# Two heads in turns beside the graph rows, one row per two tiles

**Profile.** One profiled execution on the slowest core, in us unless ns is written; L12 is line 12 of the kernel. 1 busy time (PEld: TensorE's weight loads), 2 busy tenths in 40 slices (PEclk: granted clock), 3 DMA queues, 4 the chain that ended last, 5 costly groups with the idle time before them and its releaser, 6 DMA issues.

```text
span 4640.0 us, 54979 instructions
## 1 busy us (share of the span) xinstructions
PE 2818.2 (61%) x14056; PEld 2100.2 (45%) x14056; DVE 3395.2 (73%) x12237; ACT 1871.2 (40%) x4101; POOL 3289.9 (71%) x3340
## 2 busy tenths in 40 slices
PE   4566666764667356754667356754667356754577
PEld 3545555543455234543455234543455234543455
DVE  4887776586777677776778677876778677877774
ACT  3555555542345233532345224532345124532344
POOL 0776655577777777777777777777777777777774
PEclk8777788876789668976789678976789578976789
DMA  2554343233333333333333333333333333333332
GB/s 70 144 136 130 101 111 102 74 105 105 106 106 106 106 105 105 106 107 105 106 105 107 106 105 106 105 107 106 105 106 107 105 106 106 105 108 108 109 109 67
DMA packets 173789, 490.13 MB, mean 106 GB/s; under 512 B 55021, under 2 KB 62827, under 8 KB 170123
## 3 DMA queue, kind: packets, MB, share of 16 engines
q0 software_dynamic: 159744, 436.42, 32.5%
q1 hardware_dynamic: 13706, 49.92, 4.2%
HBM read 484.42 MB, written 1.70 MB: 105 GB/s over the span
## 4 chain that ended last, share of the span: by engine, by line
POOL 51%; issue 21%; PE 14%; DVE 8%; ACT 5%; DMA 2%; POOLq 0%; SPq 0%; DVEq 0%; ACTq 0%
POOL gath L316 51%; PE psO L395 3%; PE psS L470 3%; PE psO L449 3%; DVE psV L939 2%; DMA gath<-in_kv_table,rowi 2%; PE psT L381 2%; DVE rneg L965 2%; ACT prow L560 1%; PE psT L430 1%; ACT pk L565 1%; ACT row L565 1%; ACT prT L515 1%; PE psS L407 1%; DVE part L874 0%
## 5 line engine op out<-in xcount | busy, mean ns | idle before, releaser
L316 POOL DMA_INDIRECT gath<-in_kv_table,rowi x3328 | 3288.3, 988 | 1301.1 <-issue 994.1
L939 DVE SCALAR_TENSOR_TENSOR psV<-gath,wmix,psV 128x256 f32<-128x256 f32 x2912 | 1391.4, 478 | 591.7 <-DMA gath<-in_kv_table,rowi 572.4
L449 PE MATMUL psO<-val,prT 128*128 128x128 f32 x5616 | 995.1, 337 | 1133.3 <-ACT prT L515 1133.3
L449 PEld LDWEIGHTS psO<-val,prT 128*128 128x128 f32 x5616 | 905.4, 246 | 1199.7 <-ACT prT L515 1054.4
L470 PE MATMUL psS<-keyT,qT 128*128 128x512 f32 (+3 forms) x1568 | 842.2, 688 | 144.7 <-ACT keyT L515 144.7
L515 ACT ACTIVATE prT<-psT 128x512 f32<-128x512 f32 (+3 forms) x979 | 510.8, 545 | 600.6 <-PE psT L430 460.8
L515 ACT ACTIVATE srow<-psS 128x512 f32<-128x512 f32 (+3 forms) x784 | 426.4, 552 | 555.8 <-PE psS L470 464.2
L470 PEld LDWEIGHTS psS<-keyT,qT 128*128 128x128 f32 x1568 | 307.9, 225 | 602.3 <-issue 300.6
L430 PE MATMUL psT<-ident,prow 128*128 128x128 f32 x2808 | 470.0, 302 | 0.0
L965 DVE TENSOR_REDUCE rneg<-srow 128x1 f32<-128x128 f32 (+12 forms) x208 | 403.9, 1942 | 16.2 <-ACT srow L515 16.2
L599 ACT ACTIVATE fexp<-fin,fneg 128x16 f32<-128x16 f32 x208 | 63.6, 306 | 807.9 <-DVE fneg L845 807.9
(11 more groups left out here) (122 smaller groups left out, 3559.7 us busy)
## 6 DMA issues: line engine op xcount, KB each, us to landing
gath<-in_kv_table,rowi POOLq DMA_INDIRECT x3328
row<-in_adj SPq DMA_DIRECT2D x13, 1455.6 KB, 9.2
pk<-in_adj SPq DMA_DIRECT2D x13, 1455.6 KB, 9.3
row<-in_adj SPq DMA_DIRECT2D x13, 207.9 KB, 10.5
pk<-in_adj SPq DMA_DIRECT2D x12, 207.9 KB, 10.6
out_x<-xs SPq DMA_DIRECT2D x25, 64.0 KB
pk<-in_wqpkT SPq DMA_DIRECT2D x1, 512.0 KB, 5.3
pk<-in_keysT SPq DMA_DIRECT2D x1, 512.0 KB, 7.5
```

The costliest lines, as they stand in the source:

```text
L316: pool.indirect_dma_start(gath[:, q, k, :], None, kv_table, bass.IndirectOffsetOnAxis(ap=rowi[:, q, k:k + 1], axis=0))\
L449: one = mm(psO[:, 0:D], prT[:, turn_parity(first, t, c), b * P:(b + 1) * P], val[:, j, :], start=(j == 0), stop=(j == t % NT))
L939: one = v.scalar_tensor_tensor(dst, gath[:, q, k, :], wmix[:, q, k:k + 1], kv_sum, ALU.mult, ALU.add)
```

**Old kernel.**

| What | Value |
|---|---|
| median of three | 4633.4 us |
| the profiled execution | 4641.85 us |
| its span | 4640.0 us |
| GpSimd (POOL) busy | 3289.9 us, 71% |
| VectorE (DVE) busy | 3395.2 us, 73% |
| TensorE (PE) busy | 2818.2 us, 61% |
| ScalarE (ACT) busy | 1871.2 us, 40% |
| chain that ended last | POOL 51%, issue 21%, PE 14%, DVE 8%, ACT 5% |
| mean granted TensorE clock | 0.792 |

**Reference program.**

```python
def gnn(h, adj, W, a):                       # h = layernorm(x)
    Wh = h @ W
    e = Wh @ a[:d] + (Wh @ a[d:]).T
    e = where(e > 0, e, 0.2 * e)
    return elu(softmax(where(adj > 0, e, -9e15), axis=1) @ Wh)

def ffn(x, Wq_pk, pk_keys, Wq, keys_table, values_table, Wo):
    q = (x @ Wq).reshape(b, n, 8, 128) * 128 ** -0.5
    kv_scores, ind = product_key_search(x, Wq_pk, pk_keys)   # per head: 16 rows and softmax weights
    k = einsum('bnhk,bnhkd->bnhd', kv_scores, keys_table[ind])
    v = einsum('bnhk,bnhkd->bnhd', kv_scores, values_table[ind])
    attn = softmax(causal(einsum('bihd,bjhd->bhij', q, k)))
    return einsum('bhij,bjhd->bihd', attn, v).reshape(b, n, 8 * 128) @ Wo

x = x + gnn(layernorm(x), adj, W, a)
x = x + ffn(layernorm(x), ...)
```

**Change tried.**

- Heads 0 and 1 take their tiles in turns: 52 steps (0.0, 1.0, 0.1, 1.1, ...), with keys, values and weights of both kept. Head 2 is unrolled behind them, heads 3 to 6 are the loop.
- One graph row goes with two steps. In an even step VectorE ends the row before, masks the next row (two long passes in four pieces each) and only then mixes; ScalarE makes the deviations at the step's start and takes the row's exponentials after the attention copies. In an odd step the row is turned and multiplied.
- ScalarE's softmax weights and the next similarities come early in every step of these heads, as they do in the other heads.
- The exponentials of a tile overwrite its scores, and the row's buffers are shared with scores, keys, values and gathers. Rows 3 to 25 have one buffer for their adjacency instead of two in turn.
- Similarity weights of heads 2 to 7 are made near the end of the 52 steps.

```diff
+            DUO = 2 * NT ; SHORT = NT - 3 ; PIECES = 4
...
+        def row_masked(first, i):
+            r = i // 2 + AHEAD
+            return r if first and i % 2 == 0 and r < NT else None
+        def row_turned(first, i):
+            r = i // 2 + AHEAD
+            return r if first and i % 2 == 1 and r < NT else None
+        def row_ended(first, i):
+            r = i // 2 + AHEAD - 1
+            return r if first and i % 2 == 0 and r < NT else None
...
 # DMA queue
+            for r in range(AHEAD, NT):
+                sp.wait_ge(t_ps, row_turn(r - 1 if r > AHEAD else 0, GC - 1) + 1)
+                load_adj(r)
...
 # ScalarE, one step
+                    if there(-1) and not late:
+                        values()
+                    if e is not None:
+                        deviations(e + 1, slice(e, e + 1))
+                    if there(3):
+                        act.wait_ge(top_done, base + (i + 2))
+                        sims_out(base + (i + 3), 1 - q, sims_bank(first, i))
                     if there(0):
+                        act.wait_ge(q_ps, base + (i + 1))
                         nc.scalar.activation(qT[:, :], ps_q, ACT.Copy, scale=SCALE).then_inc(q_ready, 1)
+                    if there(2):
+                        weights(base + (i + 2), q)
+                    if r is not None:
+                        row_out(r)
+                        if r + 1 < NT:
+                            row_relu(r + 1)
...
                     if there(-2):
+                        for c in range(chunks(first, i - 2)):
...
                             copy(prT[:, k, 0:width], psT[k][:, 0:width]).then_inc(pT_ready, 1)
+                    if e is not None:
+                        norm2_out(e)
+                    if m is not None:
+                        row_weights(m)
...
                     if there(-1) and not early:
                         exponentials()
-                    if first:
-                        weights(t + 2, q)
-                        if t + AHEAD < NT:
-                            deviations(t + AHEAD + 1, slice(t + AHEAD, t + AHEAD + 1))
-                            norm2_out(t + AHEAD)
-                        next_sims()
...
 # VectorE
+            pieces = [(N * k // PIECES, N * (k + 1) // PIECES) for k in range(PIECES)]
...
+            def row_mask2(r):
                 dve.wait_ge(g_relu, r + 1)
+                e = edges_of(r)
+                masked[r] = [step(v.scalar_tensor_tensor(e[:, a:b], wh2[:, a:b], ALPHA / (1.0 - ALPHA), e[:, a:b],
+                                                         ALU.mult, ALU.add)) for a, b in pieces]
...
-                    if first and t + AHEAD + 1 < NT:
-                        row_mask(t + AHEAD + 1)
-                    if first and t + AHEAD < NT:
-                        row_denominator(t + AHEAD)
+                    if e is not None:
+                        row_end(e)
+                    if m is not None:
+                        row_mask1(m)
+                    if e is not None:
+                        row_norm(e)
+                    if m is not None:
+                        row_mask2(m)
+                        row_mask3(m)
+                    if r is not None:
+                        row_denominator(r)
                     mix(0)
```

More of the change, by code:

```diff
@@ L133, in gat_then_product_key_attention, with row_of, edges_of @@
         WTs, wa2 = oT, oS
-        graph_e = prow[:, 1, :]
+        def row_of(r):
+            return rows[r] if r in rows else graph_row_buf
+        def edges_of(r):
+            return edges[r] if r in edges else graph_e
         psS = [bank("psS0"), bank("psS1")]
@@ L231, in turn_parity, with base_of, chunk_base, duo @@
-        def turn_parity(first, t, c):
-            return (tile_turn(0, True, t, c) if first else chunk0(t) + c) % 2
+            for i in range(DUO + NT if first else NT + 3 if last else NT):
+                yield i, lambda d, i=i: not (first and i + d < 0) and not (last and i + d >= NT)
+        def base_of(h, first):
+            return 0 if first else h * NT
+        def chunk_base(h, first):
+            return 0 if first else h * NCH
+        def duo(first, i):
+            return first and i < DUO
@@ new lines, in tile, with own, head_of, starts_head @@
+        def tile(first, i):
+            if duo(first, i):
+                return i // 2
+            return (i - DUO) % NT if first else i % NT
+        def own(first, i):
+            return i % 2 if duo(first, i) else 0
+        def head_of(h, first, i):
+            if duo(first, i):
+                return i % 2
+            return 2 + (i - DUO) // NT if first else h + i // NT
+        def starts_head(first, i):
+            return i in (0, 1, DUO) if first else i == 0
+        def scores_of(first, i):
+            if duo(first, i) and i // 2 < SHORT:
+                return short[:, i % 2, :]
+            return srow[:, i % 2, :]
@@ new lines, in chunks, with chunk0 @@
+        def chunks(first, i):
+            return chunks_of[tile(first, i)]
+        def chunk0(first, i):
+            if first:
+                return sum(chunks(first, k) for k in range(i))
+            return chunk_at[i % NT] + (i // NT) * NCH
+        def row_masked(first, i):
[4 more added lines that the diff above has]
+            return r if first and i % 2 == 1 and r < NT else None
@@ new lines, in row_ended, with weights_of @@
+        def row_ended(first, i):
+            r = i // 2 + AHEAD - 1
+            return r if first and i % 2 == 0 and r < NT else None
+        def weights_of(first, i):
+            h = i - (DUO - 5) + 2
+            return h if first and 2 <= h < H else None
+        row_turns, tile_turns = {}, {}
+        turns = 0
+        for r in range(AHEAD):
+            row_turns[r] = turns
+            turns += GC
+        for i in range(DUO + NT):
+            if row_turned(True, i) is not None:
+                row_turns[row_turned(True, i)] = turns
+                turns += GC
+            if i >= 2:
+                tile_turns[i - 2] = turns
+                turns += chunks(True, i - 2)
@@ L245, in _, with score_bank @@
+        def score_bank(first, i, c):
+            return psS[(chunk0(first, i) + i + 1 + c) % 2]
         @block.sync
@@ L274, in _, with load_pk @@
[L274 to L278, removed]
+                    .then_inc(adj_loaded[r % 3], 16)
+            def load_pk(to, first, last):
+                for s in range(PS):
+                    sp.dma_start(to[0:DK, 0, s, :, :], wqpkT[s, first:last].rearrange("h k c -> k h c"))\
+                        .then_inc(pk_loaded, 16)
+                    sp.dma_start(to[0:DK, 1, s, :, :], keysT[s, first:last].rearrange("h k n -> k h n"))\
+                        .then_inc(pk_loaded, 16)
@@ new lines, in load_wq, with load_wo @@
+            def load_wq(h, slot):
+                sp.dma_start(wq_now[:, slot, :], Wq[:, h * D:(h + 1) * D]).then_inc(wq_loaded[slot], 16)
+            def load_wo(h, slot):
+                sp.dma_start(wo_now[:, slot, :], Wo[h * D:(h + 1) * D, :]).then_inc(wo_loaded[slot], 16)
+            load_pk(pk, 0, 2)
+            for r in range(AHEAD):
+                load_adj(r)
+            for h in range(2):
+                load_wq(h, h)
+                load_wo(h, h)
+            for r in range(AHEAD, NT):
+                sp.wait_ge(t_ps, row_turn(r - 1 if r > AHEAD else 0, GC - 1) + 1)
+                load_adj(r)
@@ L280, in _ @@
+            sp.wait_ge(gneg_ready, NT)
+            load_pk(pk_late, 2, H)
+            for h in range(2, H):
+                sp.wait_ge(q_ps, DUO - 1 if h == 2 else h * NT)
+                load_wq(h, 0)
+                sp.wait_ge(y_ps, DUO - 1 if h == 2 else h * NT)
+                load_wo(h, 0)
             for t in range(NT):
@@ L306, in _, with section @@
             nc.gpsimd.tensor_copy(identb[:, :], ident[:, :]).then_inc(consts_ready, 1)
[L308 to L313, removed]
+            def section(h, first, last):
+                base = base_of(h, first)
+                for i in range(DUO + NT if first else NT):
+                    q = i % 2
+                    pool.wait_ge(rows_ready, base + (i + 1))
+                    pool.wait_ge(kv_ready, base + (i + 1))
                     held(pool, "pool")
@@ L318, in head @@
                             .then_inc(gathered[q][k // GROUP], 16)
-            every_head(pool, head)
+            sections(pool, section)
         @block.tensor
@@ L411, in _, with find_sims @@
[L411 to L431, removed]
-                    one.then_inc(t_ps, 1)
[L434 to L439, removed]
+            def find_sims(x_tile, weights, place):
+                mm(place, xT[:, x_tile * P:(x_tile + 1) * P], weights, start=True, stop=True).then_inc(sims_ps, 1)
@@ new lines, in early_weights @@
+            def early_weights(h):
+                return simw[:, h, :, :].rearrange("p s k -> p (s k)")
+            graph_row(0)
+            turn_norm2(0)
```

(219 more changed lines are left out.)

281 lines of the change are left out of this document (127 added, 154 removed).

**Forecast.** It took a ScalarE–VectorE loop in the row-and-two-tiles pairs as the bound: a mean loss of 10 us over 23 pairs, 230 us, slower than before. It expected 4858 us, 8 times in 10 within 4760 to 4940, slower 0.75.

**After the run.** Run time went up by 4.6%.

The changed kernel takes 4845.47 us (median of four, 4838.81 to 4851.14) against 4633.51 us before: a ratio of 1.0457, 95% interval 1.0439 to 1.0475, so 212 us slower. The profiled execution took 4838.81 us; its span is 4837.0 us, 197.0 more than before's.

A forecast was written before the change was run, and what follows sets the result against it.

The forecast's parts named there:

- The pace before: Head 0 with graph rows, kernel before: a 34.6 us step plus a 19.8 us tile, 54.4 us per row and two tiles.
- The loop: Even steps: ScalarE makes rstd, then idles before the softmax weights while VectorE normalises, runs long passes and searches; 15.8 us.
- The pair in the middle: A row with two tiles, middle of the head: 34.6 + 16 + 15.8 = 66.4 us, 12 more than before.
- the old step: ScalarE's serial work for a row plus a tile in head 0, kernel before: 34.6 us between sets of attention copies.
- the second tile: ScalarE's added work per pair: 34.6 less row copies 9.8, exponential and relu 6.0, some 3 of normalisation; 16 us.
- Early and late pairs: Over the 23 pairs: early tiles, short on ScalarE, lose about 1 us, late ones about 18.
- mean of 10 us a pair: Average loss between early and late pairs; over 23 pairs it makes 230 us.
- The start and the other heads: Outside the pairs: the start stays within 10 us, heads 2 to 7 keep 19.8 us a tile.
- The other side: Strongest rival: ScalarE gets ahead of the loop, pairs about 45 us, 23 times 9 us less, 4430 us; faster 0.20.

**Why the prediction was right, and which of its sizes were not.**

**The cause.** The changed kernel is 212 us slower because ScalarE's list in even steps makes a loop with VectorE. ScalarE makes the deviations of the ended graph row (the reciprocal standard deviation that its normalisation needs) only when all of its odd step's work is behind it; VectorE runs the long passes over the next row only after that normalisation; and ScalarE's softmax weights, next in its list but for two short entries, need the search that follows those passes. In the middle of the heads ScalarE stood 15.57 us in each pair of steps; beside the graph rows of the kernel before it never waited there. With only these two entries of its list put elsewhere (deviations in the odd step, weights behind the row's exponentials) the kernel took 4650.67 us instead of 4845.47, 0.3% above the kernel before; with VectorE's adjacency pass, the one that masks a row by its adjacency, moved behind the first long pass as well, it took 4585.1 us, 1.1% less than before. Both keep the turns of the two heads and the single adjacency buffer, so neither of these made the kernel slow. TensorE's mean granted clock fell too, from 0.79 before to 0.72 between 110 and 1000 us; with the two entries moved it was still 0.74, so it is not the cause either.

**The pace before: right.** The prediction took a graph row and two tiles at 54.4 us, from a step of 34.6 us and a tile of 19.8. Measured from the deviations of row 16 to those of row 17, about where it read its step, the step is 34.8.

**The loop: right, and its length too.** It said that ScalarE makes the deviations, then stands idle at the softmax weights while VectorE normalises, runs the long passes and searches, and put that at 15.8 us; the trace of the changed kernel has 15.57.

**The pair in the middle: nearly right.** It forecast 66.4 us, 12 more than before; rows 16 to 17 took 64.8 us, 10.2 more. Nearly all of the difference lies in ScalarE's own work, 49.2 us (64.8 less 15.6) where the sum had 50.6: 34.6 for the old step and an estimated 16 for the second tile. If the old step kept its 34.8, the second tile took 14.4; which of the two shrank is not shown.

**Early and late pairs: mis-sized.** The prediction let early pairs lose about 1 us and late ones about 18. Of the first 8 pairs the first lost nothing, the second and third 11.1 and 8.7 us, the others 3.2 to 6.9: 5.3 us each on the mean. ScalarE's standstill was at least 14.8 us in these too. The last 7 lost 11.8 to 18.3 us, 14.1 on the mean, and only the last came to 18. No row had been read there; both ends were stretched from one step in the middle. A straight line from 1 to 18 would give 3.7 us for the first 8, 9.9 for the middle 8, which lost 8.0, and 15.7 for the last 7. The errors are of opposite sign, so the mean of 10 us a pair (8.9 measured) and the total of 4858 us (4845.5 measured) came out close partly by luck. Its own sum, 4633 and 230 us, is 4863 and not 4858.

**The start and the other heads: right.** The prediction kept the start within 10 us and the heads behind at 19.8 us a tile. The first gather began at 116.0 us instead of 113.6, and GpSimd does 81 gathers per 100 us in the heads behind, as before.

**What the prediction did not name.** VectorE waits 164.5 us in all for the adjacency, as rows from the fourth on share one buffer. It cost nearly nothing here: with the loads left out the kernel took 4832.08 us, 13 less, and the wait turned into one for the deviations, 295.6 us instead of 134.7. It matters once the loop is open: with ScalarE's two entries moved, moving VectorE's adjacency pass behind the first long pass was worth another 66 us.

**The other side.** As the strongest way to a faster kernel it named that ScalarE gets ahead of the loop, with pairs of 45 us and 4430 us in all. ScalarE could not, by the order of its list. With its order and VectorE's adjacency pass changed, pairs took 50.3 us on the mean and the kernel 4585.1 us.

**What to carry to other kernels.**

When two engines work off fixed lists, follow each wait to the entry that releases it and ask what stands ahead of that entry; a light engine (ScalarE is busy 39% here) can set the pace through one entry that stands too late and one that stands too early. Overlapping two streams gained nothing here while such a round trip was in the step. The waits shown may hide one another: taking away one of 164.5 us returned 13. Estimate both ends of a loop whose steps grow, not its middle alone.

**What the runs showed of the hardware.**

A gather's instruction on GpSimd takes 0.95 us by itself, and in the kernel before 3.23 and 3.35 us beside VectorE's passes of 3.62 us, both of whose inputs lie in SBUF; beside passes in four pieces it took 1.57 to 1.75 us. The mixing on VectorE, one of whose inputs lies in PSUM, left gathers at 0.95 us. The Trainium skill, "SBUF — State Buffer", in "SBUF: two separate sides", says that a VectorE operation with two SBUF inputs and a GpSimd operation that reads SBUF exclude each other for a whole instruction. These rows agree as far as the gather goes: both times it ended 0.82 us after the end of the pass that it met, while the passes kept their 3.62 us. Two SBUF inputs were not needed for it: beside VectorE's adjacency pass of 1.89 us, which has one tensor as input, a gather took 1.78 us and ended 0.81 us after the pass.

Cutting the first long pass into four raised it from 3.62 to 3.82 us, 0.07 us for each instruction more. The Trainium skill, "Perfetto Trace Analysis", in "Optimizing Scalar/DVE Operations", gives about 60 ns of overhead for a VectorE operation on SBUF. The trace agrees, with 67 ns. The second long pass, whose pieces hand on a running maximum, grew more: from its start to the end of the value that it yields, 4.60 us (743.20 to 747.80) against 3.82 (734.29 to 738.11) in the same kernel with its passes in one piece.
